# Linear attention: the head-sum matmuls 128 columns wide, each head column read eight times

## The edit

The moving operand of the head sums is read with each of its 16 columns repeated 8 times (`wide` is a view with a step of zero in its last dimension), so each matmul writes 128 columns of PSUM instead of 16. The readers of the sums (ScalarE's root, VectorE's refinement) take every eighth column through `head_sums`. Nothing else changes.

```diff
+        def head_sums(k):
+
+            return sums_bank[k][:, :].rearrange("p (t h d) -> p t h d", h=H, d=DH)[:, :, :, 0]
+
...
-                sums = sums_bank[k][:, 0:NT * H].rearrange("p (t h) -> p t h", h=H)
+                sums = head_sums(k)
...
-                act.activation(root[:, k, :, :], sums_bank[k][:, 0:NT * H].rearrange("p (t h) -> p t h", h=H),
+                act.activation(root[:, k, :, :], head_sums(k),
                                ACT.Sqrt, bias=eps_rms[:, 0:1], scale=1.0 / DH).then_inc(root_done.sem, 1)
...
-                    last = pe.matmul(sums_bank[k][:, H * i:H * (i + 1)], sq[:, k, i * P:(i + 1) * P], m.head_cols[:, :],
-                                     start=True, stop=True)
+                    last = pe.matmul(sums_bank[k][:, i * P:(i + 1) * P], sq[:, k, i * P:(i + 1) * P],
+                                     wide(m.head_cols[:, :], DH), start=True, stop=True)
```

## The computation

```python
def rms_norm_multihead(x, weight):
    x32 = x.astype(jnp.float32)
    normed = x32 * jax.lax.rsqrt(jnp.mean(x32 * x32, axis=-1, keepdims=True) + EPS)
    return normed.astype(x.dtype) * weight

K = X.reshape(B, L, H, d)
Q = rms_norm_multihead((X @ Wq.T).reshape(B, L, H, d), q_norm_w)
V = rms_norm_multihead((X @ Wv.T).reshape(B, L, H, d), v_norm_w)
W = jnp.cumsum(jnp.einsum('blhd,blhe->blhde', K, V), axis=1)
out = jnp.einsum('blhd,blhde->blhe', Q, W).reshape(B, L, D)
```

## The kernel as it stood

| what | value |
|---|---|
| time, median of 3 runs | 317.14 us |
| time of the profiled execution | 316.48 us |
| its span on cores 0 to 7 | 314.5, 310.2, 310.8, 313.7, 310.7, 310.0, 310.0, 314.4 us |
| granted TensorE clock on cores 0 to 7, mean over the span | 0.984, 0.994, 0.995, 0.984, 0.994, 0.994, 0.994, 0.984 |
| busy on core 0 | TensorE 91%, its weight loads 51%, VectorE 67%, ScalarE 66%, GpSimd 31% |
| the linear attention on core 0 | from about 165 to 195.3 us |

### Profiler output for the unedited kernel

The page is one execution under the profiler, slowest core; times in us unless marked ns, Lnnn a source line. Parts: engine busy times, 40 slices in busy tenths (PEclk is TensorE's granted clock), DMA queues, the critical chain, the costliest instruction groups (busy, mean ns, idle before and its releaser), DMA issues. The chain is left out here.

```text
span 314.5 us, 6708 instructions; the slowest of 8 cores (310.0 to 314.5 us)
## 1 busy us (share of the span) xinstructions
PE 285.4 (91%) x2643; PEld 161.3 (51%) x2682; DVE 211.1 (67%) x493; ACT 206.8 (66%) x379; POOL 96.9 (31%) x145
## 2 busy tenths in 40 slices
PE   5899987889889999999989998789898998999996
PEld 3637654333323454777785655333233354577775
DVE  6695775798895064976576454499898225697555
ACT  2186124598898657998934012469898963999890
POOL 6136326899982012122112040501010001022211
PEclk9999979999999999999999699999999999999999
DMA  4319900000000000000000000000000000000001
GB/s 119 42 34 237 272 25 2 2 0 2 0 3 0 2 2 1 2 0 2 2 0 3 0 2 4 0 0 2 2 1 2 0 3 0 2 0 2 3 2 33
DMA packets 11666, 6.39 MB, mean 20 GB/s; under 512 B 3146, under 2 KB 10612, under 8 KB 11636
## 3 DMA queue, kind: packets, MB, share of 16 engines
q1 hardware_dynamic: 11636, 5.97, 7.5%
HBM read 5.70 MB, written 0.26 MB: 19 GB/s over the span
## 5 line engine op out<-in xcount | busy, mean ns | idle before, releaser
L1079 DVE TENSOR_REDUCE s_mx<-s_raw 128x2 f32<-128x1024 f32 x64 | 75.0, 1219 | 8.6 <-PE s_raw L1261 8.4
L1165 ACT ACTIVATE s_prob<-s_low 128x512 f32<-128x512 f32 x128 | 67.0, 606 | 5.6 <-PE s_low L1294 5.1
L1605 ACT ACTIVATE e_h_hi<-e_hid,m_b 128x512 bf16<-128x512 f32 x64 | 49.0, 766 | 7.4 <-PE e_hid L1633 6.3
L1509 DVE TENSOR_TENSOR e_h_lo<-e_h_full,e_h_hi 128x512 bf16<-128x512 f32 x50 | 34.0, 691 | 26.2 <-ACT e_h_full L1614 25.9
L1614 ACT ACTIVATE e_h_full<-e_hid,m_b 128x512 f32<-128x512 f32 x64 | 49.1, 768 | 0.0
L1648 PE MATMUL e_yps<-m_w_hi,e_h_hi 128*128 128x128 bf16 x232 | 41.6, 219 | 0.3
L1650 PE MATMUL e_yps<-m_w_hi,e_h_lo 128*128 128x128 bf16 x232 | 41.5, 219 | 0.0
L1649 PE MATMUL e_yps<-m_w_lo,e_h_hi 128*128 128x128 bf16 x232 | 41.5, 219 | 0.0
L1294 PE MATMUL s_low<-s_q,s_k 32*128 32x512 bf16 x128 | 34.9, 383 | 3.6 <-ACT s_q L1155 3.4
L1693 POOL TENSOR_TENSOR e_h_lo<-e_h_full,e_h_hi 128x512 bf16<-128x512 f32 x14 | 16.2, 1157 | 70.1 <-ACT e_h_full L1614 70.1
L1314 PE MATMUL s_av<-s_prob,m_v_wide 128*32 128x256 f32 x448 | 35.7, 390 | 1.1 <-ACT s_av_s L1170 1.1
(11 more groups left out here) (379 smaller groups left out, 534.6 us busy)
## 6 DMA issues: line engine op xcount, KB each, us to landing
w_raw<-in_L_ffn_W SPq DMA_DIRECT2D x16, 256.0 KB, 6.2
m_x<-in_L_attn_x SPq DMA_DIRECT2D x1, 256.0 KB, 3.0
mx_phases<-in_L_attn_pos_phases SPq DMA_DIRECT2D x1, 256.0 KB, 3.7
out_x<-m_x SPq DMA_DIRECT2D x1, 256.0 KB, 2.3
m_w_g<-in_L_attn_Wg SPq DMA_DIRECT2D x1, 128.0 KB, 3.1
mx_w_raw<-in_L_ffn_weight SPq DMA_DIRECT2D x1, 64.0 KB, 2.9
m_w_pv<-in_L_attn_Wpv SPq DMA_DIRECT2D x1, 64.0 KB, 3.2
m_w_mk<-in_L_attn_Wk SPq DMA_DIRECT2D x1, 64.0 KB, 3.1
```

Source lines behind the costliest of these rows:

```text
L1079: dve.tensor_reduce(mx[:, i, h:h + 2], raw[raw_turn(m) % 2][:, :, :], AX.X, ALU.max, negate=True)\
L1165: act.activation(prob[:, prob_slot(g, i) + first + place, :], low[low_turn(m, place) % 3][:, :], ACT.Exp)\
L1509: dve.tensor_tensor(h_lo[:, e % SETS, c, :], h_full[:, c, :], h_hi[:, e % SETS, c, :], ALU.subtract)\
L1605: act.activation(h_hi[:, e % SETS, c, :], hid[n % 4][:, :], ACT.Gelu_apprx_tanh, bias=m.b1[:, e, c:c + 1])
```

## Measured

New time over old: 0.9926, so faster.

| | before | after |
|---|---|---|
| time, median | 317.14 us | 314.25 us (314.11 to 314.77, 5 runs) |
| ratio to before | | 0.9926, 95% interval 0.9905 to 0.9946 |
| time of the profiled execution | 316.48 us | 314.77 us |
| its longest span | 314.5 us, core 0 | 312.8 us, core 4 |

By the ratio the kernel is 0.74% faster, about 2.3 us; the two medians lie 2.9 us apart. The first view is the list of cores of the profiled execution after.

The account below looks back on a forecast made before the run. The prediction took TensorE to bound the linear attention, through its clock on the slowest core: 317.14 - 3.2 for the drop + 0.1, about 314.0 us, 8 times in 10 between 313.0 and 317.5.

Parts of the forecast that it names:

- That the fall sets the end: Linear attention: the clock drop on cores 0, 3 and 7, the three longest spans at 313.7 to 314.5 us, sets the end.
- What the fall costs a core: From the value sums to the end: the clock drop costs 3.2 us, comparing cores 3 and 0 with core 5.
- That columns keep the clock up: Head sums: 1,792 more TensorE columns in two microseconds keep the clock up on all cores; otherwise time stays near 317.2 us.
- The price of the wide passes: Head sums on TensorE: widening all sixteen passes from 16 to 128 columns adds about 0.04 us.
- The 0.1 us allowed to ScalarE's and VectorE's spread-out reads: Readers of the head sums: as many elements as before, but farther apart, allowed 0.1 us.
- The fear that reading a column eight times makes a pass slow: Head sums: sixteen passes at half-clock pace add 1.8 us, the drop stays, time 319.0 us; chance of any slower result 0.07.

## Review

### Why the prediction was right

**The main cause.** Before the change TensorE's granted clock fell to the lower of its two levels, 1.2 GHz, on some cores in the middle of the linear attention, and these cores set the time. The matmuls in front of the fall had few columns; making the head sums wide kept the clock up. In the profile before, cores 0, 3 and 7 fell and ended at 313.7 to 314.5 us; the other five ended by 310.8. With the sums 128 columns wide none of 40 cores fell there, and the time went from 317.14 to 314.25 us.

**That the fall sets the end** held. In 18 further executions of the kernel before, 51 of 144 cores had a mean clock below 0.99, as only the cores that fell have it in the traces, and in 17 executions at least one of the eight did. The one execution without any took 314.62 us.

**What the fall costs a core** was put at 3.2 us, from comparing cores of one execution (the starts and ends of core 0 and core 5 give 3.1). Measured across the change, the way from the value sums to the end went from 142.5 us on a core that fell to 139.5 us. That is 3.0 us net, and 3.2 with the cost of the wide passes put back. In the profile before itself, a core that did not fall needed 139.4 us. Most of the cost is in the state matmuls behind the sums, which ran at the lower level: eight passes took 2.07 us and now take 1.16, twelve took 2.93 and now take 1.60, together 2.2 us.

**That columns keep the clock up** was called the least certain step. It held as far as the runs go. With the sums kept narrow but done twice, the value sums took 1.92 us instead of 1.03 and the query sums 2.98 instead of 1.06; every one of 32 cores fell, and the time was 320.09 us. With the sums kept narrow and two 512-column matmuls added beside them, no core fell and the time was 314.45 us. With one more narrow matmul, a shift of 0.2 us and hardly any columns, 30 of 80 cores fell and the time was 317.20 us. So what keeps the clock up is neither busy time nor the shift, nor the form of the sums: it is wide matmuls in this stretch. The prediction gave no bound on how many columns are needed; with the value sums alone widened (314.42 us) or the query sums alone (314.18 us) no core fell either. The runs change columns and the number of wide matmuls together, so what exactly the chip counts stays open.

**The price of the wide passes** was undersized: 0.04 us predicted, 0.19 measured (1.03 to 1.12 us for the value sums, 1.06 to 1.16 for the query sums). The prediction compared with eight passes of 273 to 275 ns each, but the longest of the eight wide passes took 338 ns in the value sums and 377 ns in the query sums; why is open. The 0.1 us allowed to ScalarE's and VectorE's spread-out reads was not needed: the root takes 0.31 us as before, and the refinement's read of the sums 0.224 us against 0.226. Together the two terms are 0.14 us against 0.19, so the errors nearly cancel. The fear that reading a column eight times makes a pass slow did not come true: a wide pass has a median of 275 ns, the same as the passes of the value product with 128 real columns.

**What replaces it as the end** was not in the prediction, which took the gain of one core as the gain of the slowest. After the change the slowest cores are those whose clock falls earlier, between 28 and 32 us; the three of them in the profile after end at 312.4 to 312.8 us, the others by 310.6. It is the same in the profiles of the three other kernels in which no core fell in the linear attention (value sums alone wide, query sums alone wide, two more fill matmuls): the cores that fell between 28 and 32 us ended at 311.8 to 312.5 us, those that did not at 309.6 to 311.8. In the two profiled executions the gain is therefore 1.7 us (316.48 to 314.77), as the one before had no core that fell between 28 and 32 us, and by the ratio it is about 2.3 us, where a core that fell gains 3.0. That the forecast of 314.0 us came within 0.3 us of the measured 314.25 is partly luck: 317.14 us was a high median for the kernel before (316.7 us in the two later sets), and the same sum from there gives 313.6.

**Busy time and the clock.** With the narrow sums done twice TensorE's records were busy 3.00 of 3.00 us in the windows before and during the fall. The Trainium skill, "TensorE: Matmul & The Clock Gate", section "What's actually happening", names two clock rates, 1.2 and 2.4 GHz, and says that they are set by "how busy the PE has been recently". The two rates agree with the trace (a granted clock of 0.50 and 1.00). But this "busy" is not the busy time of the records. The measurement decides: a full share of busy time does not show that the clock will hold.

### What to carry to other kernels

Where the granted clock falls although TensorE shows no gap, look at the shapes in front of the fall. Matmuls with a full stationary tile and few moving columns take nearly as long as wide ones (1.03 us for eight passes at 16 columns, 1.12 at 128), so widening them by a view with a step of zero costs little (0.19 us for both sums here) and can replace fill matmuls that cost time of their own (0.43 us for two). On eight cores, compare the list of cores and their mean clock over many executions before the time: a fall that strikes a core one time in three strikes at least one of eight almost always (here in 17 of 18 executions).

### What the runs showed of the hardware

- The clock of the same program on the same chip falls on different cores from execution to execution; where the sums begin on a core does not decide it alone. In the profile before, core 3 began them at 171.1 us and fell, core 2 at 171.4 us and did not.
- What a fall costs depends on where it comes. In the linear attention a core with it needed 142.5 us from the value sums to the end, one without it 139.4. Between 28 and 32 us it comes with spans longer by about 2 us. Core 0 of the profile after had 0.57 between 40 and 44 us instead, and ended at 310.3 us, core 1 with no fall anywhere at 310.0.
- The early fall also stands behind thin work: on core 4 after, eight passes of one column each from 25.34 us (0.95 us) and eight more from 26.21 us (1.05 us). Core 1, whose clock did not fall there, has the same passes, from 24.07 and 24.94 us. That these passes are the cause was not tried.
